# A gated cross-attention layer in fp32: new order of scores, value products and small steps, all iterations written out

**Trace summary.** How to read it: one execution, slowest core, us unless ns; L and a number is a source line. 1 busy time by engine, 2 the same in 40 slices (tenths; PEclk the granted TensorE clock), 3 DMA queues, 4 the chain that set the end, 5 groups by cost and what they waited for, 6 DMA issues and landing times.

```text
span 319.2 us, 6590 instructions
## 1 busy us (share of the span) xinstructions
PE 281.6 (88%) x1813; PEld 239.1 (75%) x1813; DVE 230.2 (72%) x598; ACT 199.4 (62%) x535; POOL 133.1 (42%) x319
## 2 busy tenths in 40 slices
PE   7975988989898999999898989999999989899733
PEld 7964877878787877778787878787878878787722
DVE  0868378787878878878878788788888786675520
ACT  1241807766684858677676858485767666666652
POOL 1152033617253553636172635446362717150451
PEclk9979599999999999999999999999999999999955
DMA  7935639182746466483928474655738260200000
GB/s 189 347 83 136 220 73 273 55 250 85 225 131 214 131 170 203 106 260 98 254 77 232 134 190 145 188 179 142 233 97 271 76 198 18 109 16 2 17 16 17
DMA packets 50746, 46.76 MB, mean 147 GB/s; under 512 B 3872, under 2 KB 48544, under 8 KB 50720
## 3 DMA queue, kind: packets, MB, share of 16 engines
q1 hardware_dynamic: 50144, 45.73, 49.4%
q10 hardware_dynamic: 576, 0.73, 0.9%
HBM read 44.11 MB, written 2.34 MB: 146 GB/s over the span
## 4 chain that ended last, share of the span: by engine, by line
PE 49%; DVE 18%; POOL 11%; issue 10%; ACT 5%; DMA 2%; POOLq 1%; DVEq 1%; SPq 0%; ACTq 0%
PE n_ps L561 18%; PE s_ps L513 15%; PE s_ps L496 6%; POOL r L473 4%; DVE tops L951 3%; POOL ve L471 3%; PE n_ps L614 3%; PE n_ps L617 2%; DVE joined L957 2%; DVE joined L963 2%; DVE stats L904 2%; DMA xq<-in_x 2%; DVE o L1002 2%; POOL mixed_k L433 1%; DVE x L1027 1%
## 5 line engine op out<-in xcount | busy, mean ns | idle before, releaser
L561 PE MATMUL n_ps<-raw,probs 65*128 65x130 f32 (+1 forms) x806 | 114.5, 279 | 0.3 <-ACT probs L764 0.3
L513 PE MATMUL s_ps<-q,keys_t 128*128 128x256 f32 x416 | 111.7, 385 | 2.4 <-issue 1.8
L561 PEld LDWEIGHTS n_ps<-raw,probs 65*128 65x128 f32 (+1 forms) x806 | 108.9, 193 | 5.2 <-DVE o L995 0.7
L764 ACT ACTIVATE probs<-s_ps,log_rstd 128x256 f32<-128x256 f32 x208 | 79.3, 509 | 10.7 <-PE s_ps L536 10.7
L513 PEld LDWEIGHTS s_ps<-q,keys_t 128*128 128x128 f32 x416 | 70.5, 192 | 9.6 <-DVE keys_t L939 2.2
L471 POOL TENSOR_SCALAR ve<-st 128x2 f32<-128x2 f32 x32 | 19.1, 596 | 108.5 <-DVE st L1011 86.1
L951 DVE TENSOR_TENSOR tops<-tops,s_ps 128x512 f32<-128x512 f32 x80 | 54.8, 684 | 11.5 <-PE s_ps L513 7.8
L904 DVE BATCH_NORM_STATS2 stats<-raw 128x6 f32<-128x256 f32 x112 | 41.8, 414 | 0.0
L939 DVE TENSOR_TENSOR keys_t<-ct,rstd_rows 128x512 f32<-128x512 f32 (+1 forms) x30 | 30.4, 1017 | 0.5 <-DMA rstd_rows<-rstd_line 0.5
L473 POOL TENSOR_TENSOR r<-ve,minus_half 128x2 f32<-128x2 f32 x32 | 22.1, 690 | 2.7
L747 ACT ACTIVATE s_ps<-zeros 128x256 f32<-128x256 f32 x16 | 6.2, 387 | 27.0 <-DVE top L970 27.0
(11 more groups left out here) (105 smaller groups left out, 418.7 us busy)
## 6 DMA issues: line engine op xcount, KB each, us to landing
raw<-in_ctx SPq DMA_DIRECT2D x15, 832.0 KB, 7.3
ct<-in_ctx_t SPq DMA_DIRECT2D x15, 832.0 KB, 7.7
rstd_rows<-rstd_line SPq DMA_DIRECT2D x15, 832.0 KB, 6.3
xq<-in_x SPq DMA_DIRECT2D x16, 128.0 KB, 2.7
xt<-in_x_t SPq DMA_DIRECT2D x16, 128.0 KB, 2.6
out_x<-result SPq DMA_DIRECT2D x16, 128.0 KB, 1.9
raw<-in_ctx SPq DMA_DIRECT2D x1, 448.0 KB, 7.2
raw<-in_ctx SPq DMA_DIRECT2D x1, 384.0 KB, 3.6
```

The costliest lines, as they stand in the source:

```text
L513: nc.tensor.matmul(scores_at(i), keys_t[p][:, i * P:(i + 1) * P], q[p][:, :], start=i % 2 == 0, stop=True, skip_group_check=True).then_inc ...
L561: last = nc.tensor.matmul(u_at(c, t), probs[c.parity][0:r, i, t * P:(t + 1) * P], raw[c.place][0:r, i, :], start=n == 0, stop=n == KT - 1, ...
L764: nc.scalar.activation(probs[p][:, i, :], scores_at(i), ACT.Exp, bias=log_rstd[p][:, i:i + 1]).then_inc(exp_done, 1)
```

**Old kernel.**

| What | Value |
|---|---|
| time, median of 3 (lowest to highest) | 319.77 us (319.76 to 320.3) |
| time of the profiled execution, and its span | 321.18 us, 319.2 us |
| busy over the span: TensorE, weight loads, VectorE, ScalarE, GpSimd | 281.6, 239.1, 230.2, 199.4, 133.1 us |
| busy from 133 to 167 us (loop): TensorE, VectorE, ScalarE, GpSimd | 31.64, 27.41, 23.27, 15.62 us |
| busy from 235 to 269 us (written out): TensorE, VectorE | 32.05, 27.59 us |
| busy from 0 to 31 us: TensorE, VectorE | 23.50, 17.75 us |
| busy from 286 to 319 us: TensorE, VectorE, ScalarE, GpSimd | 20.84, 12.48, 17.44, 10.94 us |
| granted clock of TensorE: 31 to 65 us, 65 to 286 us, 286 to 319 us | 0.90, 1.00, 0.78 |

**Reference program.**

```python
x = x + jnp.tanh(g_xattn[0]) * attention(_layernorm(x), ctx, ctx, ...)
x = x + jnp.tanh(g_ffn[0]) * ffn(_layernorm(x), ...)

def attention(query, key, value, ...):
    q = _layernorm(query, ln1_w, ln1_b)
    k = _layernorm(key, ln2_w, ln2_b)
    v = _layernorm(value, ln3_w, ln3_b)
    qk = jnp.einsum('bqd,bkd->bqk', q, k)
    probs = jax.nn.softmax(qk / inv_scale_factor, axis=2)
    return _layernorm(jnp.einsum('bqk,bkd->bqd', probs, v), ln4_w, ln4_b)

def ffn(x, W_r, W_k, W_v, mu_r, mu_k):
    x_prev = jnp.concatenate([jnp.zeros((B, 1, C)), x[:, :-1, :]], axis=1)
    xr = mu_r * x + (1.0 - mu_r) * x_prev
    xk = mu_k * x + (1.0 - mu_k) * x_prev
    r = jax.nn.sigmoid(jnp.einsum('btc,dc->btd', xr, W_r))
    k_act = jnp.square(jax.nn.relu(jnp.einsum('btc,dc->btd', xk, W_k)))
    return r * jnp.einsum('btc,dc->btd', k_act, W_v)
```

**Patch.**

- All twenty iterations are written out; the hardware loop is gone, and with it waits against computed values.
- Six instead of four tiles of scores of the next batch are computed among the first value sum. Tile 12 moves into the bank of tile 10, and tile 11, now the last score, stands alone; the key product and the receptance products are split and stand around tile 10.
- The second value sum is cut differently around the transposes of the maximum, and its last two products stand behind the shifts. VectorE scales the first part of the next keys ahead of reading the second value sum.
- The variances of the two later layer norms move from GpSimd to VectorE. GpSimd's Newton step for the keys, VectorE's transpose of its result and the write of it to memory move to one iteration earlier.
- Head: 20 filler products instead of 44, and some more further on; the statistics of batch 0 stand ahead of the gate constants; its keys are handled in four parts, and its scores begin behind the second part.
- Tail: for the last batch the key mix, ReLU, square and final sum are VectorE's, the receptance has a bank of its own, and the residual with bias comes first on GpSimd.

```diff
-EARLY = 4
+EARLY = 6
...
-CLOCK_UP = 44
+SCORE_ORDER = tuple(range(10)) + (12, 10, 11)
+BANK_TILES = ((0, 1), (2, 3), (4, 5), (6, 7), (8, 9), (10, 12), (11,))
...
 def run_pipeline(engine, iteration):
-    first, last = LAG, 10
-    assert (last - first) % 4 == 0
-    for n in range(-AHEAD, first):
-        iteration(Batch(n, n // 4, n % 4, True))
-    with engine.Fori(0, (last - first) // 4) as four:
-        for k in range(4):
-            q = first + k
-            iteration(Batch(four * 4 + q, four + q // 4, q % 4, False))
-    for n in range(last, B + LAG):
+    for n in range(-AHEAD, B + LAG):
...
+        def receptance_at(c):
+            return s_ps[3][:, 0:SQ] if is_last(c) else n_ps[:, SQ:2 * SQ]
+        FIRST_PARTS = tuple((lo, min(lo + 4, KT)) for lo in range(0, KT, 4))
...
-                nxt, new, old = b.shift(1), b.shift(2), b.shift(-2)
+                old, new, ahead = b.shift(-2), b.shift(2), b.shift(RAW_AHEAD)
                 if b.known and b.n == -AHEAD:
+                    load_queries(new)
                     load_first_raw()
-                do(load_queries, new)
-                if nxt.known and nxt.n == 0:
+                    load_raw(ahead)
+                    load_queries(ahead)
                     no_line_for_first()
                 else:
-                    do(write_line, nxt)
-                    do(read_rows, nxt)
-                if not (new.known and new.n == 0):
-                    do(load_keys, new)
-                do(load_raw, b.shift(RAW_AHEAD))
-                do(store, old)
+                    if b.known and b.n == -1:
+                        load_raw(ahead)
+                        load_queries(ahead)
+                        load_keys(new)
+                    else:
+                        do(load_keys, new)
+                        do(load_raw, ahead)
+                        do(load_queries, ahead)
+                    do(write_line, new)
+                    do(store, old)
+                    do(read_rows, new)
...
             def root(c, which):
-                st, ve, r = ((st4, ve4, r4), (st5, ve5, r5))[which]
-                if which == 0:
-                    pool.wait_ge(o_steps, c.upto(2, 2))
-                else:
-                    pool.wait_ge(x1_steps, c.upto(3, 3))
+                ve, r = ((ve4, r4), (ve5, r5))[which]
+                pool.wait_ge(eps_added, c.upto(2, which + 1))
                 if which == 0 and not c.first(1):
                     pool.wait_ge(x1_steps, c.shift(-1).upto(3, 2))
                 if which == 1 and not c.first(1):
                     pool.wait_ge(y_done, c.shift(-1).upto(1, 1))
-                stand_alone()
-                nc.gpsimd.tensor_scalar(ve[:, :], of_tiles(st[:, :], SQUARES), 1.0 / D, EPS, ALU.mult, ALU.add).then_inc(eps_added, 1)
-                pool.wait_ge(eps_added, c.upto(2, which + 1))
                 nc.gpsimd.tensor_tensor(r[:, :], ve[:, :], minus_half[:, :].broadcast_to([P, QT]),
                                         ALU.pow).then_inc(ln_rstd, 1)
             def iteration(b):
                 nxt, prev, old, new = b.shift(1), b.shift(-1), b.shift(-2), b.shift(2)
-                do(newton, nxt)
-                do(mix, old, 0)
+                if is_last(prev):
+                    residual_with_bias(prev)
+                if not is_last(old):
+                    do(mix, old, 0)
                 do(mix, old, 1)
                 do(value_columns, nxt)
                 do(query_bias, nxt)
-                do(residual_with_bias, prev)
+                if not is_last(prev):
+                    do(residual_with_bias, prev)
                 do(query_roots, new)
                 do(root, prev, 0)
                 do(root, prev, 1)
-                do(final, old)
+                do(newton, new)
+                if not is_last(old):
+                    do(final, old)
             run_pipeline(pool, iteration)
...
-                for n, (lo, _) in enumerate(KEY_PARTS):
-                    if i == lo:
-                        pe.wait_ge(keys_done, c.upto(NK, n + 1))
-                bank = i // 2
-                if i % 2 == 0 and not c.first(1):
+                if c.first(1):
+                    pe.wait_ge(first_keys, i // 4 + 1)
+                else:
+                    for n, (lo, _) in enumerate(KEY_PARTS):
+                        if i == lo:
+                            pe.wait_ge(keys_done, c.upto(NK, n + 1))
+                bank = bank_of(i)
+                begins = all(SCORE_ORDER.index(i) <= SCORE_ORDER.index(other) for other in BANK_TILES[bank])
+                if begins and not c.first(1):
                     pe.wait_ge(exp_done, c.shift(-1).upto(KT, exponentials_of(bank)))
                 if bank == BANKS - 1 and c.shift(-2).exists() and not c.first(2):
                     pe.wait_ge(y_evac, c.shift(-2).upto(2, 2))
-                nc.tensor.matmul(scores_at(i), keys_t[p][:, i * P:(i + 1) * P], q[p][:, :], start=i % 2 == 0, stop=True,
+                nc.tensor.matmul(scores_at(i), keys_t[p][:, i * P:(i + 1) * P], q[p][:, :], start=begins, stop=True,
                                  skip_group_check=True).then_inc(scores_done, 1)
...
-            def keep_clock_up():
-                for _ in range(CLOCK_UP):
-                    nc.tensor.matmul(n_ps[:, 0:P], ident[:, :], ident[:, :], start=True, stop=True, skip_group_check=True)
...
+            def keep_clock_up(bank, products):
+                for _ in range(products):
+                    nc.tensor.matmul(bank[:, 0:P], ident[:, :], ident[:, :], start=True, stop=True, skip_group_check=True)
...
-            def receptance_and_key(c):
-                pe.wait_ge(mixed, c.upto(2, 1))
+            def key_product(c):
+                if is_last(c):
+                    pe.wait_ge(last_mixed, 1)
+                else:
+                    pe.wait_ge(mixed, c.upto(2, 1))
                 if c.first(1):
                     pe.wait_ge(late_consts_in, 16 * N_LATE)
                 if c.shift(3).exists():
                     pe.wait_ge(zq_done, c.shift(3).upto(1, 1))
                 elif c.shift(1).exists():
                     pe.wait_ge(u_done, c.shift(1).upto(QT, 1))
-                nc.tensor.matmul(n_ps[:, 0:SQ], w_t[:, 1, :], mixed_k[:, :], start=True, stop=True, skip_group_check=True)
-                pe.wait_ge(mixed, c.upto(2, 2))
+                nc.tensor.matmul(n_ps[:, 0:SQ], w_t[:, 1, :], mixed_k[:, :], start=True, stop=True,
+                                 skip_group_check=True).then_inc(key_done, 1)
+            def receptance(c):
+                pe.wait_ge(mixed, c.upto(2, 1 if is_last(c) else 2))
+                to = receptance_at(c)
                 for t in range(QT):
-                    last = nc.tensor.matmul(n_ps[:, SQ + t * P:SQ + (t + 1) * P], mixed_r[:, t * P:(t + 1) * P],
+                    last = nc.tensor.matmul(to[:, t * P:(t + 1) * P], mixed_r[:, t * P:(t + 1) * P],
                                             w_t[:, 0, :], start=True, stop=True, skip_group_check=True)
                 last.then_inc(rk_done, 1)
...
-                ends = b.known and b.n == B - 1
                 if b.known and b.n == -AHEAD:
-                    keep_clock_up()
-                for i in range(EARLY, 6):
-                    do(scores, b, i)
-                do(transpose_y, old)
+                    keep_clock_up(s_ps[1], 20)
+                if is_last(old):
+                    keep_clock_up(s_ps[5], 4)
                 do(scores, b, 6)
                 do(queries, nxt)
-                for i in range(7, 10):
+                if nxt.known and nxt.n == 0:
+                    transpose_queries(nxt)
+                    keep_clock_up(s_ps[1], 10)
+                do(transpose_y, old)
+                for i in (7, 8, 9, 12):
                     do(scores, b, i)
-                do(receptance_and_key, old)
-                for i in range(10, KT):
-                    do(scores, b, i)
-                if not (prev.known and prev.n == B - 1):
-                    for n in range(0, 4):
+                if is_last(prev):
+                    keep_clock_up(s_ps[5], 8)
+                if is_last(old):
+                    keep_clock_up(s_ps[5], 6)
+                do(key_product, old)
+                do(scores, b, 10)
+                do(receptance, old)
+                do(scores, b, 11)
+                if b.known and b.n == 0:
+                    pe.wait_ge(zq_done, nxt.upto(1, 1))
+                    keep_clock_up(n_ps, 3)
+                if not is_last(prev):
+                    for n in range(0, 3):
                         do(pv, prev, 1, n)
                     do(transpose_tops, b)
-                    for n in range(4, 10):
+                    if b.known and b.n == 0:
+                        keep_clock_up(n_ps, 5)
+                    for n in range(3, 8):
                         do(pv, prev, 1, n)
                     do(transpose_top_cols, b)
-                    for n in range(10, KT):
```

(233 more changed lines are left out.)

**After the run.** Change in run time: +3.2%.

The changed kernel took 331.11 us (328.61 to 331.93), the kernel before 320.03 us beside it. The ratio is 1.0321, with a 95% interval of 1.025 to 1.0392: slower, where faster had been forecast. The profiled execution took 331.93 us, with a span of 330.0 us.

A forecast was written before the change was run, and what follows sets the result against it. TensorE, busy 31.64 of 34 us, was taken to bound the middle of the kernel. From 319.8 us, 9.5 (middle), 3 (tail) and 1 us (head) were subtracted, giving 306.3 us; predicted 306.5 us, range 301 to 313.

The forecast's parts named there:

- a gain of 9.5 us in the middle: Middle, on TensorE: 12.2 us of waits removed, 3 us of new waiting, 0.5 us from writing out the loop; about 9.5 us.
- 3 us in the tail: Tail, from 300.77 us: residual, second mix, last sum and variances leave GpSimd's queue or move to VectorE; about 3 us.
- 1 us in the head: Head: statistics go ahead of the gate constants and scores start after two parts of the keys; 1 us gained.
- the waits for the joined maximum and for the first exponentials: Middle, TensorE's waits once in each batch, 7.5 and 4.7 us: the change can remove up to 12.2 us.
- the only new wait is for the read of the second value sum: Middle: reading that sum now stands on TensorE's path; estimated 0.2 us back in each of 15 batches, 3 us.
- the strongest way to the other side: Middle: busier VectorE reads the second value sum 1.2 us late in each of 15 batches; about 321 us; slower: 0.03.
- writing out the loop gives 0.5 us: Middle: no added work, TensorE no less busy in batches already written out (32.05 of 34 us); 0.5 us gained.
- moving two value products behind the shifts: Middle: two products between shifts and query transposes cover the first exponentials' 4.7 us wait, but delay the second value sum's read.

**Why the prediction was wrong.**

The forecast was 306.5 us, from a gain of 9.5 us in the middle (12.2 - 3 + 0.5 is 9.7), 3 us in the tail and 1 us in the head. The kernel became slower, 331.1 us. The main cause is the order on VectorE. The change put the transpose of the keys' reciprocal deviations, which waits for GpSimd's Newton step, ahead of VectorE's read of the first value sum, and at the same time left only one score between the last value product and the query products, which reuse the bank that this read frees. With the transpose alone moved behind the read the kernel took 321.7 us, 9.4 us less, and a batch went from 18.30 to 17.62 us (0.68 us in 14 batches is 9.5 us).

1. *That the waits for the joined maximum and for the first exponentials, 12.2 us together, go.* Right: from 31 to 292 us they fell from 12.6 to 1.8 us.
2. *That the only new wait is for the read of the second value sum, 0.2 us a batch, 3 us in all.* This is the step that failed. That wait came, at 0.29 us (4.1 us), but it was the smaller part. The change also moved three producers nearer to their readers, and the sum had none of them: the query products wait 11.5 us for the first read, the second value sum waits 7.2 us for ScalarE to read the receptance from the same bank, and the key product waits 4.0 us for GpSimd's mix. All of TensorE's waits that the traces list from 31 to 292 us went from 17.9 to 30.3 us, and the middle grew by 13.4 us at an unchanged 251 us of TensorE work.
3. *That VectorE could come late to the read of the second value sum, by 1.2 us a batch, because it is too busy (the strongest way to the other side, priced at 321 us).* The engine was right, the read and the reason were not. It came late to the read of the first value sum, which cost TensorE 0.83 us a batch, and it came late while idle: it stood 1.02 us ahead of the transpose, waiting. The kernel before had almost the same idle time ahead of that transpose (0.88 us in one batch, 9.3 us in 13 waits), at no cost to this read, which came first there. The forecast counted busy time and added operations; a wait at the head of an engine's order holds back all that stands behind it and shows in no busy time. The Trainium skill says that the queues of ScalarE, VectorE and GpSimd are strictly first in, first out ("PSUM — Partial Sum Buffer", Engine vs sequencer instructions). The trace agrees: the read began 0.74 us after the last value product had ended, right behind the transpose, and 0.08 us after it in the kernel before.
4. *That the Newton step could move to the end of GpSimd's iteration at no cost.* The diff showed this move, and the sum left it out. Its first operation took 0.21 us before and 1.15 us (median) after, because it now starts together with VectorE's scaling of the keys (1.09 us) and ends with it. With that operation given to VectorE the kernel took 326.9 us, 4.3 us less; the next Newton operation then took 0.62 us beside the same scaling. Where the transpose stood behind the read, the first operation still took 1.15 us, but VectorE waited for the Newton step for 0.7 us in all instead of 15.7 us. The kernel before had the same lengthening on another step: GpSimd's variance of the later layer norm took 1.08 us beside a scaling of 1.34 us, where its median was 0.22 us, so its trace could have warned of it. The Trainium skill ("SBUF — State Buffer", SBUF: two separate sides) has a port pair that VectorE and GpSimd hold by turns for a whole instruction, also for a VectorE operation with two inputs in SBUF against a GpSimd operation that reads SBUF. The trace agrees: the GpSimd operation ended 0.06 us after VectorE's.
5. *That writing out the loop gives 0.5 us.* Right in sign, too small: with eight iterations back in the loop the changed kernel took 335.4 us, 4.3 us more. The busy times before (31.64 and 32.05 of 34 us) show little of it; the batch lengths before show it plainly, 17.5 us in the loop and 17.25 us outside, which is 2 us for eight batches.
6. *That moving two value products behind the shifts gains more than it costs.* Their return to the old place, with the transpose behind the read, gave 321.0 us against 321.7 us: no difference that the runs can tell. The wait for the first exponentials (4.5 us) was exchanged for the wait for the second read (4.6 us).
7. *Tail 3 us, head 1 us.* The tail gave 2.5 us, the head 0.1 us. The tail's number is near, but its cause is open: besides GpSimd's shorter queue, which the forecast counted, the granted clock there rose from 0.61 to 1.00, which it did not count, and the last batch's key product went from 1.22 to 0.70 us. The batch after the first maximum became 1.6 us longer (19.36 against 17.75 us), with one wait of 1.70 us before TensorE's first scores of the next batch; just ahead of it VectorE waited once, for 3.2 us, for the broadcast rows of its keys, against 0.5 us before. No run tests that loss.

After the transpose, part of what kept the kernel from the forecast is the same kind of wait. With the feed-forward's transposes of y put back ahead of the query products as well, and one more score between, it took 318.6 us, 0.6 to 1.4% faster than before, with a batch of 17.21 us. The wait of 0.56 us for ScalarE's read of the receptance remains. Simply putting the receptance one score earlier is no cure: in the changed kernel it cost 4.9 us (336.0 us). A version without that wait, with another bank for the receptance, was not tried, so what it is worth is open. This kernel still lies 12.1 us above the forecast, and the two largest waits left to TensorE in its middle are 7.7 us (this one) and 4.3 us (for the read of the second value sum); no run shows what removing them gives.

**What to carry to other kernels.**

When steps change places on an engine, write down for each moved step what it waits for, and who needs the steps behind it; a step of 0.2 us that waits belongs behind the read that a full engine is about to ask for. A wait that is removed by putting work between producer and reader takes that work from between another pair: count the cover of every pair before and after, not only of the one that is mended. Measure the length of one batch between two equal events; here it found the loop's cost and the price of each step that was moved back to a tenth of a microsecond, where busy shares did not.

**What the runs showed of the hardware that I had not expected.**

- A small GpSimd operation (128x13) took 0.21 us alone and 1.15 us when it started together with a VectorE multiplication of two SBUF inputs of 1.09 us. The kernel before shows the same for one of 128x2: 0.22 us in the median, 1.08 us beside a multiplication of 1.34 us.
- The same kernel had batches of 18.7 us and more inside a hardware loop of two trips and 18.30 us outside. In one looped batch of 18.71 us the wait of the key product for GpSimd's mix was 0.54 us against 0.31 us and the wait for the read of the second value sum 0.48 us against 0.29 us, which together make the 0.4 us; the wait for ScalarE's read of the receptance was 0.56 us in both. So two hand-overs between engines are later in the loop, not all; what in it costs the time was not separated.
